# A float32 attention kernel of two layers: ring sets loaded in two parts, deviations ahead of the last normalisation, and attention splits moved towards the pair's end

## What was changed

The set of four ring tiles that a head reads is loaded in two parts, where it was loaded at once. The first part holds q's channels for all four tiles and both kinds of bias rows of tiles 0 and 1, the second the bias rows of tiles 2 and 3. Each part is issued behind a renewal of bias rows of the other head, and the score operands (K1, K2, Q2) take the place in the queue where the set was. For each pair but the first, the set of the odd head is loaded within the pair and not at the end of the one before. On VectorE the deviations of the next x go in front of the last pair's normalisation, and the variance's intake in front of the last attention tile's low part. In the last pair, the splits of attention tiles 0 to 3 move from steps 8, 10, 12, 14 to 10, 12, 14, 14, and ScalarE's copy of the projection's second weight chunk moves behind the split of tile 4.

```diff
--- before.py
+++ after.py
@@ -60,6 +60,8 @@
 
 
 LATE = 3
+
+ATTN_AT = {10: (0,), 12: (1,), 14: (2, 3)}
 ORDER = ["SSMABC"] * STEPS
 
 
@@ -312,14 +314,19 @@
                 rows = both_rows("r", p, e * HW + a * BH, BH).rearrange("r (a s) -> r a s", a=1)
                 sp.dma_start(ring.bitcast(F32)[REL_H, first:first + 2, :], rows.to_broadcast([2 * BH, BB, S])).then_inc(done, 16)
 
+            def load_set_part(e, p, i):
+
+                dst = ring.bitcast(F32)[:, SET * e:SET * (e + 1), :]
+                if i == 0:
+                    src = split_dram["q"][bass.ds(p, 1), e * HD:(e + 1) * HD, PART["q"][0], :].rearrange("a r s -> r a s")
+                    sp.dma_start(dst[CHANNELS], src.to_broadcast([HD, SET, S])).then_inc(set_loaded[e][0], 16)
+                src = split_dram["r"][bass.ds(p, 1), (2 + e) * HW:(3 + e) * HW].rearrange("a (b r) l s -> (r l) (a b) s", b=BB)
+                sp.dma_start(dst[REL_W, 2 * i:2 * i + 2], src).then_inc(set_loaded[e][i], 16)
+                load_bias_rows(e, p, i, set_loaded[e][i])
+
             def load_set(e, p):
-                dst = ring.bitcast(F32)[:, SET * e:SET * (e + 1), :]
-                src = split_dram["q"][bass.ds(p, 1), e * HD:(e + 1) * HD, PART["q"][0], :].rearrange("a r s -> r a s")
-                sp.dma_start(dst[CHANNELS], src.to_broadcast([HD, SET, S])).then_inc(set_loaded[e][0], 16)
                 for i in range(2):
-                    src = split_dram["r"][bass.ds(p, 1), (2 + e) * HW:(3 + e) * HW].rearrange("a (b r) l s -> (r l) (a b) s", b=BB)
-                    sp.dma_start(dst[REL_W, 2 * i:2 * i + 2], src).then_inc(set_loaded[e][i], 16)
-                    load_bias_rows(e, p, i, set_loaded[e][i])
+                    load_set_part(e, p, i)
 
             def next_bias_rows(e, p, n, a):
 
@@ -373,6 +380,7 @@
 
                 next_bias_rows(0, p, n, 2)
                 if not first:
+                    load_set_part(1, p, 0)
                     odd_sums(lb, p - 1, g - 1)
                 next_bias_rows(0, p, n, 3)
                 if first:
@@ -380,8 +388,9 @@
                     sp.wait_ge(v_dead, CT * (lb + 1))
                     sp.sem_inc(gate, 1)
                     load_score_codes(1)
-                load_score_ops(1, p)
-                if not first:
+                    load_score_ops(1, p)
+                else:
+                    load_set_part(1, p, 1)
                     load_sums(lb, p - 1, g - 1)
                 if not last:
 
@@ -395,22 +404,25 @@
 
                     sp.wait_ge(sc_done, STEPS * (n + 1))
                     sp.sem_inc(gate, 1)
-                    load_set(0, p + 1)
+                    load_score_ops(0, p + 1)
 
                 next_bias_rows(1, p, n + 1, 2)
+                if not last:
+                    load_set_part(0, p + 1, 0)
                 even_sums(lb, p, g)
                 next_bias_rows(1, p, n + 1, 3)
                 if not last:
-                    load_score_ops(0, p + 1)
+                    load_set_part(0, p + 1, 1)
                 if max_ahead:
 
                     sp.wait_ge(max_done, STEPS * (n + 3))
                     sp.sem_inc(gate, 1)
                     load_max_ops(0, p + 2)
                 if not last:
+
                     sp.wait_ge(sc_done, STEPS * (n + 2))
                     sp.sem_inc(gate, 1)
-                    load_set(1, p + 1)
+                    load_score_ops(1, p + 1)
                 else:
 
                     sp.wait_ge(pv_done, STEPS * (HEADS * lb + 6) + PROBS)
@@ -837,15 +849,11 @@
 
                         act.wait_ge(max_done, STEPS * HEADS * (lb + 1))
                         w_high(lb, QKV_CHUNKS)
-                    if last_pair and t in (8, 10, 12, 14):
-                        c = t // 2 - 4
+                    for c in ATTN_AT.get(t, ()) if last_pair else ():
 
                         act.wait_ge(sc_done, 2 * STEPS * g + STEPS + (0, 0, 6, 8)[c])
                         act.wait_ge(an_ready, PAIRS * lb + c + 2)
                         attn_high(c)
-                    if last_pair and t == 14:
-                        act.wait_ge(sc_done, 2 * STEPS * (g + 1))
-                        w_high(lb, QKV_CHUNKS + 1)
 
             w_high(0, 0)
             for k in range(CT):
@@ -895,6 +903,7 @@
                 act.wait_ge(pv_done, STEPS * HEADS * (lb + 1) + PROBS)
                 act.wait_ge(an_ready, PAIRS * (lb + 1))
                 attn_high(4)
+                w_high(lb, QKV_CHUNKS + 1)
                 act.wait_ge(an_ready, PAIRS * (lb + 1) + 1)
                 attn_high(5)
                 act.wait_ge(y_done, (CT - 1) * lb + 2)
@@ -973,8 +982,8 @@
                         recips(g - 1)
                     if t in (11, 13) and not first_pair:
                         normalise_half(lb, p - 1, (t - 11) // 2)
-                    if last_pair and t in (8, 10, 12, 14):
-                        attn_low(lb, t // 2 - 4)
+                    for c in ATTN_AT.get(t, ()) if last_pair else ():
+                        attn_low(lb, c)
 
             def x_stats(n, c, xT=xT):
                 for half in range(2):
@@ -1116,11 +1125,11 @@
                     x_stats(n, c)
                 x_aggregate(n)
                 means_out(n)
+                deviations(n)
                 for half in range(2):
                     normalise_half(lb, PAIRS - 1, half)
+                variances_in(n)
                 attn_low(lb, 5)
-                deviations(n)
-                variances_in(n)
                 for c in range(CT):
                     x_norm(n, c)
                 dve.wait_ge(resid_loaded, 16 * n)
```

## What the kernel has to compute

```python
def _gn(v, G=32, eps=1e-5):
    B_, H_, W_, C_ = v.shape
    g = v.reshape(B_, H_, W_, G, C_ // G)
    m = jnp.mean(g, axis=(1, 2, 4), keepdims=True)
    s = jnp.var(g, axis=(1, 2, 4), keepdims=True)
    return ((g - m) / jnp.sqrt(s + eps)).reshape(v.shape)

def attention(x, Wqkv, Wproj, bproj, rel_pos_h, rel_pos_w):   # the same in both layers
    qkv = (x @ Wqkv).reshape(B, S, 3, hn, hd)
    q, k, v = jnp.transpose(qkv, (2, 0, 3, 1, 4)).reshape(3, B * hn, S, hd)
    r_q = q.reshape(B * hn, H, W, hd)
    rel_h = jnp.einsum('bhwc,hkc->bhwk', r_q, Rh)
    rel_w = jnp.einsum('bhwc,wkc->bhwk', r_q, Rw)
    bias = (rel_h[..., :, None] + rel_w[..., None, :]).reshape(B * hn, S, S)
    attn = jax.nn.softmax(scale * jnp.einsum('bqc,bkc->bqk', q, k) + bias, axis=-1)
    out = jnp.einsum('bqk,bkc->bqc', attn, v)
    return out.reshape(B, H, W, C) @ Wproj + bproj

x = x + attention(_gn(x), ...)   # layer 0
x = x + attention(_gn(x), ...)   # layer 1
```

## The kernel as it stood

| | |
|---|---|
| time, median of 3 | 4028.95 us (4027.94 to 4029.24) |
| the profiled execution's own time | 4030.44 us |
| its span | 4028.5 us |
| PE (TensorE matmul) busy | 3931.1 us, 98% |
| DVE (VectorE) busy | 2765.5 us, 69% |
| ACT (ScalarE) busy | 2081.7 us, 52% |
| POOL (GpSimd) busy | 367.9 us, 9% |
| granted TensorE clock, mean | 0.996 |
| DMA queue of SyncE | 841.13 MB, 62.3% of 16 engines' span |
| chain that ended last | PE 78%, DMA 6%, ACT 5%, issue 5%, DVE 4%, SPq 2%, ACTq 1% |

### One profiled run, no edit

How to read it: one execution, slowest core, us unless ns; L and a number is a source line. 1 busy time by engine, 2 the same in 40 slices (tenths; PEclk the granted TensorE clock), 3 DMA queues, 4 the chain that set the end, 5 groups by cost and what they waited for, 6 DMA issues and landing times.

```text
span 4028.5 us, 58833 instructions
## 1 busy us (share of the span) xinstructions
PE 3931.1 (98%) x18916; PEld 3027.3 (75%) x18916; DVE 2765.5 (69%) x2861; ACT 2081.7 (52%) x2248; POOL 367.9 (9%) x119
## 2 busy tenths in 40 slices
PE   7999999999999999999999999999999999999998
PEld 6966689666886668866688667886678866788666
DVE  5388843887439874488754886548864589645985
ACT  2277622775327752277532775337752377423774
POOL 2100021001110011100111001110011100111001
PEclk9999999999999999999999999999999999999999
DMA  7666556665576655666556665566656666566665
GB/s 269 238 200 201 179 215 252 192 208 167 215 260 202 205 168 218 245 205 204 183 214 241 205 201 193 209 234 204 197 192 226 231 204 198 186 231 219 209 195 187
DMA packets 294844, 846.35 MB, mean 210 GB/s; under 512 B 67544, under 2 KB 143704, under 8 KB 272544
## 3 DMA queue, kind: packets, MB, share of 16 engines
q1 hardware_dynamic: 276144, 841.13, 62.3%
q10 hardware_dynamic: 18432, 1.60, 0.3%
HBM read 626.31 MB, written 235.14 MB: 214 GB/s over the span
## 4 chain that ended last, share of the span: by engine, by line
PE 78%; DMA 6%; ACT 5%; issue 5%; DVE 4%; SPq 2%; ACTq 1%; DVEq 0%; POOL 0%; POOLq 0%
PE ps L529 12%; PE ps L531 12%; PE ps L530 12%; PE ps L558 7%; PE ps L577 7%; PE ps L579 6%; PE ps L593 6%; PE ps L592 6%; PE ps L598 6%; PE ps L656 4%; ACT R L775 2%; DMA R<-r_scratch 2%; DVE R L937 2%; ACT p L772 1%; DMA recips_scratch<-rs 1%
## 5 line engine op out<-in xcount | busy, mean ns | idle before, releaser
L937 DVE TENSOR_TENSOR R<-p,R 128x1024 fp32r<-128x1024 f32 x768 | 951.5, 1240 | 221.9 <-ACT R L775 195.2
L772 ACT ACTIVATE p<-ps 128x1024 f32<-128x1024 f32 x768 | 789.9, 1028 | 520.6 <-PE ps L579 376.0
L917 DVE TENSOR_REDUCE nmax<-ps 128x1 f32<-128x1024 f32 x768 | 936.7, 1220 | 137.8 <-PE ps L558 131.8
L529 PE MATMUL ps<-R 128*128 128x512 f32 (+1 forms) x2880 | 1006.5, 349 | 14.4 <-DVE R L1017 8.7
L531 PE MATMUL ps<-R 128*128 128x512 f32 (+1 forms) x2880 | 1001.9, 348 | 0.0
L530 PE MATMUL ps<-R 128*128 128x512 f32 (+1 forms) x2880 | 1001.5, 348 | 0.0
L775 ACT ACTIVATE R<-ps 128x1024 fp32r<-128x1024 f32 x768 | 786.5, 1024 | 0.0
L1142 POOL TENSOR_TENSOR R<-wraw,R 128x1536 fp32r<-128x1536 f32 x97 | 360.9, 3720 | 3514.0 <-ACT R L763 3514.0
L529 PEld LDWEIGHTS ps<-R 128*128 128x128 f32 x2880 | 547.0, 190 | 94.0 <-DVE R L1017 9.5
L592 PE MATMUL ps<-R,V 128*65 128x512 f32 x1536 | 605.0, 394 | 10.9 <-ACT attn L763 8.6
L593 PE MATMUL ps<-R,V 128*64 128x512 f32 x1536 | 605.0, 394 | 0.0
(11 more groups left out here) (53 smaller groups left out, 2141.4 us busy)
## 6 DMA issues: line engine op xcount, KB each, us to landing
R<-q_scratch SPq DMA_DIRECT2D x96, 1024.0 KB, 6.7
R<-r_scratch SPq DMA_DIRECT2D x576, 128.0 KB, 4.9
wraw<-in_wqkv SPq DMA_DIRECT2D x75, 768.0 KB, 5.7
q_scratch<-R SPq DMA_DIRECT2D x48, 1024.0 KB, 4.7
k_scratch<-R SPq DMA_DIRECT2D x48, 1024.0 KB, 4.2
r_scratch<-R SPq DMA_DIRECT2D x48, 1024.0 KB, 5.3
R<-k_scratch SPq DMA_DIRECT2D x192, 256.0 KB, 3.9
R<-k_scratch SPq DMA_DIRECT2D x96, 512.0 KB, 4.6
```

The lines of the kernel that those rows point to most:

```text
L529: pe.matmul(out, a[0], b[0], start=first, stop=False)
L917: dve.tensor_reduce(nmax[:, e, j:j + 1], D(1) if spare and j % 2 else D(2), AX_X, ALU.max, negate=True).then_inc(max_taken, 1)
L937: dve.tensor_tensor(Pl[u % PROBS], p32[:, u % 2, :], Ph[u % PROBS], ALU.subtract).then_inc(lo_ready, 1)
```

## On the chip

Run time went down by 0.98%.

| | before | after |
|---|---|---|
| time, median | 4028.44 us (4024.26 to 4029.24) | 3982.96 us (3981.89 to 3988.8) |
| ratio, 95% interval | | 0.9902 (0.9888 to 0.9915) |
| span of the profiled execution | 4028.5 us | 3980.0 us |
| PE busy | 3931.1 us | 3911.8 us |
| granted TensorE clock, mean | 0.996 | 0.999 |

The kernel is 45.5 us faster by the medians and about 39 us by the ratio, whose interval runs from 34 to 45 us; the spans of the profiled executions differ by 48.5 us. First the waits of TensorE in the kernel after, whole span: us in total, times, longest.

The account below looks back on a forecast made before the run. The prediction took the kernel to be bound by TensorE, so that only its waits can be won: 4029 - 17 (deviations) - 12 (loads) - 3 (end of the attention) = 3997 us, range 3984 to 4014.

Parts of the forecast that it names:

- The deviations: At the second group sum: issued earlier on VectorE, they save TensorE 2.1 us in each of eight images, 17 us.
- slow matmuls: Behind late bias-row loads the first matmuls take about twice their time; 3 us to be won there.
- The loads: At the scores: loads spread behind renewals win 9 of 14.3 us of r_scratch waits, plus 3 us, together 12 us.
- The end of the attention: Last pair: tile 4's low part no longer meets GpSimd's work, ending TensorE's 0.55 us wait; about 3 us in eight images.
- The strongest way to the other side: Bias rows behind the set's first part late by half a microsecond in 88 heads: 44 us lost, 4041 us; slower 0.05.

Follow-up runs that it names:

- a second comparison: The kernel after, unchanged, run again beside the kernel before: 3979.53 us beside 4023.64, ratio 0.9894 (0.9876 to 0.9912).

## Afterwards

### Why the prediction was right, and where its sizes fell short

Forecast were 3997 us and a gain of 32 us, in a range of 3984 to 4014; measured were 3982.96 us, 1 us under that range, and gains of 45.5 us and, in a second comparison, 44.1 us (about 39 and 43 by the ratios). The direction and the mechanisms that the forecast named were right. It fell short mainly because it gave the clock a price at one of two kinds of waits only, and left out two smaller waits.

**The main cause.** The largest part of the gain is TensorE's wait for the deviations ahead of the second group sum. VectorE works out that statistic in about a microsecond, but the kernel before had it behind a normalisation and a low part, and TensorE stood about 2.2 us in each of eight units. With this reordering alone the kernel was 31.3 us faster (ratio 0.9922, 0.9899 to 0.9944), over two thirds of the whole. Matmul by matmul, the whole change saves 26.8 us there.

**The deviations: forecast 17 us, 26.8 in that stretch.** The wait itself was sized well: 18.8 us of waits before (with 1.1 us of the start), none in the units after, and no new wait for the last attention tile, whose low part came later as forecast and still ended in time. What was missed is the granted clock: in the profiled execution five of eight spells of 3.41 us at half clock stood at this wait, and half of each is lost, 8.5 us. The forecast gave slow matmuls a price only at the loads, where it had seen them.

**The loads: forecast 12 us; 11.6 with the sets alone, about 16 net in the pairs of the whole change.** The total came out, but the pieces are not those of the forecast, so part of it is luck. It took 9 us of the 14.3 us of waits away, and net they fell by 4.4 us, to 9.9. Three spells at the loads (5 us) went, where it had 3 us. About 3 us more came from a wait at the start of the last pair's second head, which the forecast did not have. The cause of the old waits is shown: the bias rows of the odd head's tiles 4 and 5 came late because a whole set stood ahead of them in the same queue. With the even head's set alone put back ahead of them, TensorE's wait for these loads rose from 9.9 to 24.9 us and the kernel was 18 us slower than with the whole change. The Trainium skill ("DMA: Bandwidth & Descriptors", section "Queues, rings and completion order") says that on each DMA engine descriptors are consumed in the order of the ring; the two numbers agree with it. The strongest way to the other side that the forecast named, bias rows for tiles 6 and 7 late behind the set's first part, did come: 12.3 us lost at step 4 of three pairs. It came in 14 of the 40 places behind the odd head's first part and in none of the 40 behind the even head's. The forecast counted 88 places where the diff has 80, and half a microsecond in each would be 40 us and not 44. When the odd head's first part was moved behind those rows, these waits went to nothing, which shows their cause.

**The end of the attention: forecast 3 us, 6.3 in the trace and 8 (3 to 13) by the ratio.** VectorE's low part no longer runs beside GpSimd's work and takes 1.28 us in place of 3.11, as forecast; that is 3.4 us. Missed were 2.9 us at the last exponentials of the last pair. With the splits of the attention tiles at later steps, two of them and not three stand ahead of these exponentials on ScalarE, and TensorE's wait of 0.3 us a unit is gone. The moved weight copy has no part in that, since it stood behind them already.

**The clock.** In the profiled execution of the kernel before, eight spells cost 14 us; by the mean granted clock of 26 further executions it is nearer 9 us. The spells began at waits of TensorE, but no wait owns one. With the deviations reordered alone, waits of up to 2.7 us for loads remained, and the three spells there went, while one came at another of them. With the loads reordered alone, two units had theirs at the group sum and not at the loads, and four had none with that wait still there. Some of the clock is so won back by more than one of the three parts: their ratios multiply to 0.987 where the whole has 0.989. Which of the waits brings a spell in a given unit was not settled, and one profiled execution of each kernel cannot tell a move that the edit caused from the change from one execution to the next.

**What is left.** At step 4, 6 to 10 us of waits for bias rows remain. Moving the odd head's first part behind those rows removed them and made the kernel 110 us slower. The row sums' load then stood right behind the set, and VectorE waited for it 136.4 us in 48 places (13.9 us before that move) and TensorE 78.7 us for VectorE; the rest is mostly half clock, 36 us.

### What to carry to other kernels

In a queue that issues in order, as this kernel's, a large load can take its time out of the slack of all that stands behind it. Before one is moved, list the deadlines of each load behind it, of small ones too: here 8 KB of row sums that came late made the kernel 110 us slower. A tiny operation whose result the bottleneck engine needs goes ahead of long ones that it does not need yet. And where the bottleneck is TensorE, count what its waits do to the granted clock beside the waits themselves: here about 9 us of a gain of 45 by the mean clock of all executions, and 14 in the profiled one. Read the mean clock of several executions before a single count of spells is taken for the kernel's.

### What the runs showed of the hardware

While TensorE had work, spells at half clock had one length, 3.41 us (in the slowest kernel two were twice as long). Their number did not follow the waits. The kernel before had eight with 33 us of waits at the group sum and the loads, up to 3.5 us long. With the deviations reordered alone there was one, with 15 us of load waits up to 2.7 us. The kernel after had none, with 9.9 us of waits no longer than 1.4 us, and with the even head's set as before there was one, with 24.9 us of waits up to 2.3 us. These are counts of one execution each; the mean clock of the kernel before moved between 0.995 and 0.998 from one execution to the next.

Beside GpSimd's work, the batch-norm statistics on VectorE took the same time as without it (1.28 and 1.27 us for two; of the ten in 5.96 us only the first few meet it). An operation with two SBUF inputs took 3.11 and not 1.28 us, and a plain float32 copy with one input 3.96 and not 0.65 us.
